# Storing an attention square in partition order and moving 120 columns per step from direct to split products

## The edit

Three things change. The store of the square writes its 128 partitions one after the other, and the loads compute the partition of a sample. In tiles 1 to 3 a direct bank holds 72 pairs of each sample (288 columns) where it held 87, and a split bank 128 (512 columns) where it held 118. The copies of the transposed embeddings out of PSUM run sample by sample, fields innermost, where they ran field by field.

```diff
-WHOLE = Shape(QUAD, PAIRS, 87, 118)
+WHOLE = Shape(QUAD, PAIRS, 72, 128)
...
             def store_square(u):
...
-                dst = AP(tensor=square_dram, offset=t * TILE * SQUARE + first,
-                         ap=[[SQUARE, QUAD], [QUAD * SQUARE, 32], [1, n]])
+                dst = AP(tensor=square_dram, offset=t * TILE * SQUARE + first, ap=[[SQUARE, TILE], [1, n]])
...
             def stacked_square(row, n):
...
-                return AP(tensor=square_dram, offset=row * SQUARE + first,
-                          ap=[[lane, LOWER], [STACK * SQUARE, n], [1, LOWER]])
+                at = row // TILE * TILE + 32 * (row % QUAD) + row % TILE // QUAD
+                return AP(tensor=square_dram, offset=at * SQUARE + first,
+                          ap=[[lane, LOWER], [SQUARE, n], [1, LOWER]])
...
# first_copy
-                    dst = AP(tensor=emb[0], offset=at, ap=[lane, [1, n], [WIDE0, TILE]])
-                    src = pp[:, bank, 0:n * TILE].rearrange("p (f b) -> p f b", b=TILE)
+                    dst = AP(tensor=emb[0], offset=at, ap=[lane, [WIDE0, TILE], [1, n]])
+                    src = pp[:, bank, 0:n * TILE].rearrange("p (f b) -> p b f", b=TILE)
...
# emb_copy
-                         ap=[[TILE * (WIDE0 if t % 3 == 0 else WIDE), 128], [1, n], [WIDE, TILE]])
-                src = pp[:, bank, 0:n * TILE].rearrange("p (f b) -> p f b", b=TILE)
+                         ap=[[TILE * (WIDE0 if t % 3 == 0 else WIDE), 128], [WIDE, TILE], [1, n]])
+                src = pp[:, bank, 0:n * TILE].rearrange("p (f b) -> p b f", b=TILE)
```

## What the kernel has to compute

```python
inner = x[:, row] * x[:, col]                       # (512, 528, 128)
fm = relu(einsum('bpd,ad->bpa', inner, attn_W) + attn_b)
scores = einsum('ba,bpa->bp', gnn_feature, fm)
attn = softmax(scores, axis=1)
z = einsum('bp,bpd->bd', attn, inner) * 100.0
h = concatenate([gnn_feature, z, gnn_feature], axis=1)
h = maximum(h @ W_top1 + b_top1, 0); h = maximum(h @ W_top2 + b_top2, 0)
y = h @ W_top3
```

## Baseline

| | |
|---|---|
| median of 3 runs | 647.52 us |
| profiled execution | 648.83 us |
| its span | 647.0 us, 11747 instructions |
| busy: TensorE, VectorE, ScalarE, GpSimd | 613.1, 559.7, 518.3, 233.4 us |
| chain that ended last | TensorE 82%, issue 5%, DMA 4%, VectorE 3% |
| direct product, one record (two per 348 columns) | 480 ns, 512 records |
| split product of 472 columns, its three passes | 440, 377, 376 ns |
| idle of TensorE before L813, ended by the load of `ymat` | 3.9 us |
| relu on ScalarE (L619), 384 of them | 854 ns |
| copy of 512 embedding values on ScalarE (L572), 27 of them | 1032 ns |

### One profiled run, no edit

How to read it: one execution, slowest core, us unless ns; L and a number is a source line. 1 busy time by engine, 2 the same in 40 slices (tenths; PEclk the granted TensorE clock), 3 DMA queues, 4 the chain that set the end, 5 groups by cost and what they waited for, 6 DMA issues and landing times.

```text
span 647.0 us, 11747 instructions
## 1 busy us (share of the span) xinstructions
PE 613.1 (95%) x4697; PEld 442.9 (68%) x4697; DVE 559.7 (86%) x359; ACT 518.3 (80%) x626; POOL 233.4 (36%) x143
## 2 busy tenths in 40 slices
PE   2599999999999999999999999999999999997976
PEld 1267787877767777767667777777666777765746
DVE  3398899899999999999999999999999999997512
ACT  3389999999898899887899899887898777894531
POOL 6784788848888288886000000000000000000000
PEclk9989999999999999999999999999999999997996
DMA  2113111131114512112102101000004411013110
GB/s 63 47 33 147 27 34 33 31 147 30 29 33 105 181 30 70 50 50 89 67 4 73 42 8 35 21 21 2 1 11 123 127 29 42 2 33 83 22 40 6
DMA packets 44026, 32.68 MB, mean 51 GB/s; under 512 B 22789, under 2 KB 40325, under 8 KB 43462
## 3 DMA queue, kind: packets, MB, share of 16 engines
q1 hardware_dynamic: 39174, 14.90, 9.3%
q0 software_dynamic: 4800, 17.05, 8.2%
HBM read 20.85 MB, written 11.08 MB: 49 GB/s over the span
## 4 chain that ended last, share of the span: by engine, by line
PE 82%; issue 5%; DMA 4%; DVE 3%; POOL 2%; ACT 1%; SPq 1%; DVEq 0%; ACTq 0%
PE pp L772 34%; PE pp L757 23%; PE pp L803 17%; PE pp L813 4%; DMA square_scratch<-square 3%; POOL rows L329 2%; DVE low L412 2%; PE pp L723 2%; PE pp L856 1%; PE pp L846 1%; PE pp L889 1%; DVE prod L386 1%; ACT fm L619 1%; DMA ymat<-square_scratch 1%; SPq L287 0%
## 5 line engine op out<-in xcount | busy, mean ns | idle before, releaser
L619 ACT ACTIVATE fm<-pp,attn_b_sb 128x944 f32<-128x944 f32 (+8 forms) x384 | 311.1, 854 | 81.6 <-PE pp L772 45.4
L386 DVE TENSOR_TENSOR prod<-emb 128x2112 f32<-128x2112 f32 (+2 forms) x128 | 301.7, 2357 | 29.6 <-ACT emb L557 18.9
L412 DVE TENSOR_TENSOR low<-prod,high 128x1416 fp32r<-128x1416 f32 (+2 forms) x128 | 207.7, 1623 | 22.1 <-ACT high L611 20.8
L345 POOL DMA_INDIRECT rows<-in_tbl_dram,ids_sb x99 | 185.7, 1876 | 50.4 <-issue 28.7
L757 PE MATMUL pp<-prod,wT 128*128 128x348 f32 (+2 forms) x512 | 183.2, 480 | 3.7 <-DVE prod L386 2.5
L611 ACT ACTIVATE high<-prod 128x1416 fp32r<-128x1416 f32 (+2 forms) x128 | 178.4, 1394 | 2.6 <-DVE prod L386 2.6
L772 PE MATMUL pp<-high,w_hi 128*128 128x472 f32 (+2 forms) x384 | 169.1, 440 | 0.0
L772 PE MATMUL pp<-high,w_lo 128*128 128x472 f32 (+2 forms) x384 | 144.6, 377 | 0.0
L772 PE MATMUL pp<-low,w_hi 128*128 128x472 f32 (+2 forms) x384 | 144.3, 376 | 0.0
L757 PEld LDWEIGHTS pp<-prod,wT 128*128 128x128 f32 x512 | 92.4, 191 | 60.8 <-issue 29.7
L803 PE MATMUL pp<-fm,diag 128*32 128x264 f32 (+2 forms) x2560 | 127.8, 344 | 0.1
(11 more groups left out here) (68 smaller groups left out, 162.4 us busy)
## 6 DMA issues: line engine op xcount, KB each, us to landing
rows_scratch<-rows POOLq DMA_DIRECT2D x4, 2048.0 KB, 6.8
yrows<-rows_scratch SPq DMA_DIRECT2D x29, 256.0 KB
rows<-in_tbl_dram,ids_sb POOLq DMA_INDIRECT x132, 2.9
square_scratch<-square SPq DMA_DIRECT2D x4, 528.0 KB
ymat<-square_scratch SPq DMA_DIRECT2D x116, 16.0 KB
rows<-in_W_top_dram SPq DMA_DIRECT2D x1, 768.0 KB, 4.7
emb<-rows_scratch SPq DMA_DIRECT2D x1, 768.0 KB, 7.9
square_scratch<-ytmp SPq DMA_DIRECT2D x1, 512.0 KB
```

The source lines that it names most:

```text
L345: pool.indirect_dma_start(out=rows[:, f, :], out_offset=None, in_=tables[f], in_offset=bass.IndirectOffsetOnAxis(ap=ids_sb[:, t, f:f + 1], ...
L386: return nc.vector.tensor_tensor(o, a, b, ALU.mult)
L412: nc.vector.tensor_tensor(low[:, s, 0:YBANKS * sh.ycols].rearrange("p (c g i) -> p c g i", c=YBANKS, g=sh.rows), split_pairs(n), high[:, s ...
L619: return nc.scalar.activation(dst, src, ACT.Relu, bias=attn_b_sb[:, 0:1])
```

## A guess before measuring

The prediction took TensorE to bound tiles 1 to 3, with VectorE close behind. Its terms, -8.7 (waits) - 4.9 (low clock) + 1 (bank shape) - 0.4 (copies), gave -13.0 us: 634.5 us, range 629 to 641.

## Measured

Change in run time: -1.6%.

The changed kernel takes 637.21 us (median of 4 runs, 636.49 to 638.04) against 647.40 us for the kernel before: a ratio of 0.9838, 95% interval 0.9817 to 0.9859: faster by 1.4 to 1.8%. Measured a second time, it took 637.69 us, a ratio of 0.9847 (0.9831 to 0.9862). The prediction said 634.5 us, range 629 to 641.

The account below looks back on a forecast made before the run.

Parts of the forecast that it names:

- two waits of TensorE: Near the end, before the last tile's first retrieval product and before the tail's products: both should vanish with the shorter store, -8.7 us.
- the low clock behind them: TensorE leaves each of the two waits slow; without them about 1.2 + 2.7 us and 1 us more come back, -4.9 us.
- the first wait and its slow stretch: Before the last tile's first retrieval product: 3.9 us idle, eight slow records about 1.2 us, split products behind 1 us.
- the second: Wait before the tail's products: 4.8 us idle vanish, and about 2.7 us come back on the tail's 24 slow records.
- 4 us for the new store: Store of the square, 528 KB from 128 partitions: about 4 us, estimated from 2048 KB landing in 6.8 us; it took 10.37 us.
- The tail's 24 products: At the end, behind TensorE's second wait: they take 5.37 us, and about 2.7 us should come back without the wait.
- the row-by-row copies at the start: Copies should ease ScalarE, which is no bound: -0.4 us at the start.
- VectorE's longer split "should use up idle time": Tiles 1 to 3: most of VectorE's added work fits its idle time, VectorE the bound in tile 3; +1 us net.
- TensorE's gain: Moving 120 columns per step from direct to split saves TensorE roughly 28 ns per step, 2.7 us over 96 steps.
- VectorE's cost: 120 more elements in VectorE's split cost up to 138 ns per step, 13 us over 96 steps.

## Review

### Why the prediction was right in its cause and 2.7 us off in its size

**Main cause, shown.** The gain comes from the store of the attention square. Put alone into the kernel before, the store in partition order gave 634.52 us against 648.94 us, 14.4 us less; the whole change gave 10.2 us (647.40 to 637.21). The forecast had 8.7 us for two waits of TensorE and 4.9 us for the low clock behind them, 13.6 us in all, so these terms were right to within 1 us. They were right place by place and not by cancellation: with the store put back alone the last two stores lie 39.01 us apart where they lay 45.09, 6.1 us less (forecast for the first wait and its slow stretch: 3.9 + 1.2 + 1), and from the last store to the end it is 21.6 us where it was 28.8, 7.2 us less (forecast for the second: 4.8 + 2.7). The 3.9 us was the page's sum over the run: 3.44 us at this place and 0.5 us at 496 us, behind the third store.

**Why the store was slow, shown.** Its destination began with a dimension of 4 (four groups of 32 rows). It took 10.4 us, while the core's transfers moved 57 GB/s with 0.20 of the 16 DMA engines busy, 3.2 of them on average; with 128 rows first it lands in 2.7 us at 225 GB/s and a share of 0.55. The four groups stored one by one, each with 32 rows first and the rows of DRAM in their old order, gave 634.78 us, so the shape of the transfer decides and the order of the rows does not. The Trainium skill, "DMA: Bandwidth & Descriptors", section "Why a DMA increments its semaphore by 16 and not by 1", says that a transfer is shared by the largest number of engines, up to 16, that divides the outermost dimension of both its sides; by that rule this store had 4 engines and has 16, an estimate. The trace agrees: the rate rose 3.9 times (225 over 57), near the 4 that 16 engines over 4 would give; the profile gives the mean share of the engines and does not count them. The forecast estimated 4 us for the new store from a larger one that lands in 6.8 us; it is shorter still, and no wait for it is left on the chain.

**The low clock, shown.** TensorE's granted clock was 0.51 and 0.53 in the stretches after its two waits for loads, and 1.00 there after the change. With the second wait left in place and filled with five matmuls that nobody reads, the kernel took 644.49 us instead of 648.94 us. About 3.7 us of that lie behind the filled wait, which lasted as long as before. The tail's 24 products gave 2.4 us of it (5.35 to 2.92 us, forecast 2.7). The network's last layers, for which the forecast had nothing, gave the rest: 16 of their records took 2.05 us where they took 3.63. That part is not steady, and some of it is luck: the same 16 records took 2.05 to 3.58 us in six profiled executions with the new store, behind another wait of 2.36 us.

**The copies: no effect.** The forecast had 0.4 us from the row-by-row copies at the start. The later copies fell from 1116 to 686 ns each, yet the kernel with store and copies took 635.02 us and with the store alone 634.52 us. At the start VectorE's first products began at 26.99 us before and at 27.06 us after: the last copy ahead of them became shorter, but then had to wait for TensorE's transposes. The first square was stored at 193.66 us before and at 193.90 us after.

**The step that failed: VectorE's longer split "should use up idle time", so the new bank shape costs +1 us net.** It cost about 3.5 us: ratios to the kernel before of 0.9847 with the new shape and 0.9793 without it, 0.0054 of 647 us. Two terms were mis-sized.

- TensorE's gain was larger: with VectorE's split step cut back to its old 1416 elements, tiles 1 and 2 took 142.67 and 142.72 us where the old shape took 144.03 and 144.05. That is 2.69 us over 64 steps, 42 ns per step where the forecast had 28.
- VectorE's cost was far larger than the idle time took up. Its split step went from 1629 to 1751 ns, 122 ns in each of 96 steps, 11.7 us in all. Cutting it back made the changed kernel 7.05 us faster (637.69 to 630.64 us) by medians, and 5.9 us by the spans of their two profiled executions (635.9 and 630.0 us), which have the same mean clock of 0.992. So at least half of VectorE's extra work showed in the time, where the forecast let all but 3.7 of its 13 us vanish.

VectorE had 6.5 us of idle time per tile in tiles 1 and 2 (137.50 busy of 144.00), more than the 3.9 us added there (32 times 122 ns), and still the tiles stayed at 143.76 and 144.14 us: the gain on TensorE was eaten whole. The average hid where the idle time lay. In tile 2 TensorE was idle for 1.11 us with the new shape, for 0.37 us with VectorE's split cut back and not at all with the old shape. The 1.11 us are three waits for VectorE, each a few microseconds after VectorE did softmax work for a finished tile between two steps. These waits account for about half of the 1.42 us that tile 2 got back when the split was cut back; the rest was not taken apart.

Nearly all of the net cost lies in tile 3, where VectorE was at 117.48 of 120 us before: 20 steps went from 90.70 to 92.97 us, 2.27 of the 2.4 us that 20 times 122 ns add, and the last steps from 39.02 to 39.95 us. In the 20 steps TensorE waited 7.2 us for VectorE (3.0 + 2.1 + 1.3 + 0.8, weight loads and products, which partly overlap) where it had waited 0.3 us with the old shape. The forecast had named VectorE as the bound there, but an average idle share did not count as slack.

### What to carry to other kernels

Look at the outermost dimension of both sides of a transfer: a leading 4 left this store at 57 GB/s where a leading 128 gave 225, and splitting it into four gave the same time as reordering the data. Price an idle stretch of TensorE with the half clock behind it, and not with its length alone: filling one wait of 4.79 us, without shortening it, was worth about 3.7 us. Before moving work to an engine that is 95 to 98% busy, take the added time as a cost that shows in good part, and test the trade with that engine's addition alone taken out.

### What the runs showed of the hardware that was not expected

The times of one kernel fall into groups. The changed kernel took 636.49 and 636.63 us in two runs and 637.80 and 638.04 us in two others, with mean granted clocks of 0.995 and 0.992; in five later runs the groups lay closer, 637.30 and 637.36 us at 0.995 and 637.69 to 638.26 us at 0.992. Two of its traces show where: near the end TensorE waits 2.36 us for VectorE, and behind this wait the last products take 3.01 us in one (628.83 to 631.84, chain of waits) and 4.18 us in the other (628.75 to 632.93). TensorE's busy time and granted clock there, in the first execution and then in the second:

```profile
628.70:632.00 3.30, 3.13 (x24) 2.83 (x24) 0.00 (x0) 1.27 (x5) 0.00 (x0) 1.00 0.00 0
```

```profile
628.70:632.95 4.25, 4.20 (x24) 4.22 (x24) 0.00 (x0) 1.47 (x4) 0.00 (x0) 0.63 0.00 0
```

In the second execution the eight records that come first take 2.04 us, where they took 1.13 us in the first:

```profile
628.75 2.04 PE pp L847 x8
630.80 2.13 PE pp L857 x14
```

So behind the same wait of 2.36 us, at the same place of the same program, the granted clock was 1.00 in one execution and 0.63 in another. In the other four profiled executions with the new store it was 0.64 to 0.67 behind this wait. The changed kernel's profiled execution, with 1.00, was a lucky one.
